# Order of TensorE's work inside a pair of half blocks, and order of the blocks, in a two-stage graph kernel

## The edit

Inside a pair TensorE now does the first half with x, packs the next pair's first half, does the second half with x, packs the next pair's second half, and then both halves with y; before, the first half with y stood between the first half with x and the first packing. The orders of the blocks of rows 2, 3, 5 and 6 are changed, which puts blocks without y at some of the places where upper units are multiplied. The turned y features of a finished row are weighed at the end of pair 6 of the next row and not in pair 7, and ScalarE saves them one to two pieces earlier to match.

```diff
@@ -38,8 +38,8 @@
 
 BIT = 2.0
 
-ORDERS = [[7, 6, 5, 4, 3, 2, 1, 0], [7, 6, 5, 4, 3, 2, 1, 0], [7, 6, 0, 5, 4, 3, 2, 1], [7, 6, 0, 5, 4, 1, 3, 2],
-          [7, 0, 6, 1, 5, 2, 4, 3], [7, 0, 1, 6, 2, 3, 5, 4], [7, 0, 1, 2, 6, 3, 4, 5], [7, 0, 1, 2, 3, 4, 5, 6]]
+ORDERS = [[7, 6, 5, 4, 3, 2, 1, 0], [7, 6, 5, 4, 3, 2, 1, 0], [7, 6, 5, 0, 4, 3, 2, 1], [7, 0, 6, 1, 5, 4, 3, 2],
+          [7, 0, 6, 1, 5, 2, 4, 3], [7, 0, 6, 1, 2, 3, 5, 4], [7, 0, 6, 1, 2, 3, 4, 5], [7, 0, 1, 2, 3, 4, 5, 6]]
 
 
 
@@ -446,6 +446,8 @@
                 for k in range(NB):
                     piece = 4 * (J * NB + k)
                     count(piece)
+                    if J > 0 and k == TURN_PAIR + 2:
+                        save_y_turn(J - 1)
                     if J * NB + k - 3 in UPPER_AT:
                         save_upper(UPPER_AT[J * NB + k - 3])
                     count(piece + 1)
@@ -456,8 +458,6 @@
                         save_x_turn(k + 1)
                     if J > 1 and k == 1:
                         save_y(J - 1, 0)
-                    if J > 0 and k == TURN_PAIR + 2:
-                        save_y_turn(J - 1)
                     count(piece + 3)
                     if J > 1 and k == 1:
                         save_y(J - 1, 1)
@@ -731,10 +731,7 @@
             weigh_x(1)
             for g in range(PAIRS):
                 J, k = divmod(g, NB)
-                lower = ORDERS[J][k] < J
                 multiply_x(J, 2 * k).then_inc(x_summed, 1)
-                if lower:
-                    multiply_y(J, 2 * k).then_inc(y_summed, 1)
                 if g + 1 < PAIRS:
                     pack((g + 1) // NB, 2 * ((g + 1) % NB))
                 if J == 0 and k < NB - 2:
@@ -743,13 +740,14 @@
                     weigh_upper(UPPER_AT[g - 2])
                 if J > 0 and k == TURN_PAIR:
                     turn_y(J - 1)
-                if J > 0 and k == NB - 1:
-                    weigh_y(J - 1)
                 multiply_x(J, 2 * k + 1).then_inc(x_summed, 1)
                 if g + 1 < PAIRS:
                     pack((g + 1) // NB, 2 * ((g + 1) % NB) + 1)
-                if lower:
+                if ORDERS[J][k] < J:
+                    multiply_y(J, 2 * k).then_inc(y_summed, 1)
                     multiply_y(J, 2 * k + 1).then_inc(y_summed, 1)
+                if J > 0 and k == TURN_PAIR + 1:
+                    weigh_y(J - 1)
                 if J == 0 and k < NB - 2:
                     weigh_x(k + 2)
                 if g in UPPER_AT:
```

## What the kernel has to compute

```python
def gnn0(X, adj, W, b):                       # first product: adj @ x
    deg = clip(sum(adj, 1) + 1, 1)
    h = (adj @ X + X) / deg
    out = relu(concat([X, h], 1) @ W + b)
    return out / max(norm(out, 1), 1e-12)

def gnn1(u, adj, W):                          # second and third product
    x = u
    for k in range(2):
        agg = adj @ x
        x = tanh(concat([agg, x], 1) @ W[k])
    return x

y = layernorm(x + gnn0(x, adj, W0, b0))
out = layernorm(y + gnn1(y, adj, W1))
```

## Where the time went without the edit

| what | before |
| --- | --- |
| median of 3 runs (lowest to highest) | 1073.97 us (1073.28 to 1078.83) |
| profiled execution, its span in the trace | 1079.72 us, 1077.9 us |
| PE, DVE, ACT busy | 931.5, 795.0, 571.0 us |
| matrix pieces read | 256 of 1 MB |
| marking one piece (L907) | 1229 ns mean |
| saving a packed pair (L914) | 689 ns mean |
| one of a pair's eight expansions (L930) | 297 ns mean |
| SyncE's DMA issue, waiting for marks (L362) | 515.5 us in total |

### One profiled run, no edit

One profiled execution on the slowest core, in us unless ns is written; L12 is line 12 of the kernel. 1 busy time (PEld: TensorE's weight loads), 2 busy tenths in 40 slices (PEclk: granted clock), 3 DMA queues, 4 the chain that ended last, 5 costly groups with the idle time before them and its releaser, 6 DMA issues. The chain is left out here.

```text
span 1077.9 us, 27254 instructions
## 1 busy us (share of the span) xinstructions
PE 931.5 (86%) x11186; PEld 672.5 (62%) x11186; DVE 795.0 (74%) x2094; ACT 571.0 (53%) x620; POOL 117.9 (11%) x136
## 2 busy tenths in 40 slices
PE   3777676776887888988989999999999999999996
PEld 3777676666676766766767777665666544444443
DVE  3888887887788799789778768877565666666664
ACT  3877777877877867777777776730122100000000
POOL 2000032023007004002000000002000000000001
PEclk9998888988988999999999999999999999999998
DMA  9999999999999999999999989930000000000000
GB/s 337 386 389 407 407 409 407 408 408 403 375 388 380 379 364 407 385 349 390 397 353 388 377 346 355 383 123 1 2 1 1 1 11 10 11 10 11 3 10 21
DMA packets 87597, 274.66 MB, mean 255 GB/s; under 512 B 21937, under 2 KB 21937, under 8 KB 87473
## 3 DMA queue, kind: packets, MB, share of 16 engines
q1 hardware_dynamic: 84928, 272.27, 65.8%
q10 hardware_dynamic: 2544, 0.62, 0.3%
HBM read 270.78 MB, written 2.10 MB: 253 GB/s over the span
## 5 line engine op out<-in xcount | busy, mean ns | idle before, releaser
L413 ACT ACTIVATE signs<-raw 128x2048 uint8<-128x2048 uint32 x256 | 488.9, 1910 | 158.2 <-DMA raw<-in_adj 156.4
L655 PE MATMUL accx<-parts,planes 128*128 128x129 f16 x4096 | 276.9, 229 | 79.6 <-DVE planes L930 79.6
L907 DVE TENSOR_SCALAR marks<-raw 128x2048 uint8<-128x2048 f32 x256 | 305.3, 1229 | 41.1 <-DMA raw<-in_adj 32.8
L655 PEld LDWEIGHTS accx<-parts,planes 128*128 128x128 fp8e4 x4096 | 261.2, 102 | 97.0 <-issue 93.2
L1113 DVE TENSOR_SCALAR ring<-packed 128x256 uint32<-128x256 uint32 (+1 forms) x736 | 147.4, 273 | 43.6 <-PE accx L785 28.9
L602 PE MATMUL ps_pack<-pow,marks 128*128 128x32 bf16 x4096 | 123.1, 177 | 31.8 <-DVE marks L907 30.1
L602 PEld LDWEIGHTS ps_pack<-pow,marks 128*128 128x128 fp8e4 x4096 | 116.8, 96 | 45.6 <-issue 38.7
L930 DVE TENSOR_SCALAR planes<-packed 128x256 uint32<-128x256 uint32 x512 | 114.9, 297 | 8.4 <-DVE packed L914 0.5
L679 PE MATMUL accy<-planes,y_pair 128*128 128x512 fp8e4 x448 | 108.8, 387 | 0.0
L785 PE MATMUL accx<-ring,x_pair 128*128 128x512 fp8e4 x448 | 100.0, 379 | 0.0
L914 DVE CAST packed<-ps_pack 128x512 uint16<-128x512 f32 x64 | 44.1, 689 | 70.3 <-PE ps_pack L602 69.7
(11 more groups left out here) (125 smaller groups left out, 735.2 us busy)
## 6 DMA issues: line engine op xcount, KB each, us to landing
raw<-in_adj SPq DMA_DIRECT2D x256, 1024.0 KB, 9.8
out<-result SPq DMA_DIRECT2D x7, 256.0 KB, 2.6
zpart<-in_x SPq DMA_DIRECT2D x6, 256.0 KB, 12.2
zpart<-in_x ACTq DMA_DIRECT2D x2, 256.0 KB, 11.3
out<-result SPq DMA_DIRECT2D x2, 128.0 KB, 2.1
w_own<-in_L_gnn_W ACTq DMA_DIRECT2D x4, 16.0 KB, 9.6
w_own<-in_L_gnn_W SPq DMA_DIRECT2D x4, 16.0 KB, 9.1
bias<-in_L_gnn_b ACTq DMA_DIRECT2D x1, 32.0 KB, 10.9
```

The lines of the kernel that those rows point to most:

```text
L413: act.activation(signs[:, piece % 2, :], raw[:, piece % SLOTS, :].bitcast(U32), ACT.Sign, accum_out=nonzero[:, piece:piece + 1]).then_inc( ...
L655: mm = pe.matmul(row_products(tile), planes[:, at, a, q * P:(q + 1) * P], parts[:, I * TB + a, 0:PARTS], start=k == 0 and a == 0 and tile ...
L907: dve.tensor_scalar(out_ap.bitcast(U8), raw[:, piece % SLOTS, :], 1.0, 64.0, ALU.is_equal, ALU.mult).then_inc(marked, 1)
```

## Measured

The kernel now needs 2.4% less time.

The changed kernel takes 1050.14 us (median of 4 runs, 1049.54 to 1051.66), against 1076.40 us for the kernel before beside it (1073.28 to 1080.12). The ratio is 0.9759, with a 95% interval of 0.9731 to 0.9787: 26 us faster, and outside the predicted range of 1052 to 1072 us.

A forecast was written before the change was run, and what follows sets the result against it. The prediction took HBM to bound mid-stream, the pack-save-expand loop its later part and TensorE the tail. Stretches of 4.8, 5.8 and about 4.7 us plus about 8 gave near 23 us; half, 12 us, gave 1062 us, range 1052 to 1072.

The forecast's parts named there:

- HBM sets the pace in the middle, the loop holds the slots back later: Mid-stream HBM gives 406 GB/s; from row block 3 the pack, save, expand, multiply loop holds slots back: 384, 379, 375 GB/s.
- The tail gets the same work: The tail after the stream is bound by TensorE and gets the same work as before.
- Both halves with y cover the save and expansion: Two y halves behind the packing cover VectorE's save and expansion; one left a 0.98 us wait for planes.
- The new orders bring some of the 13 us pairs near 11, so that the slots run dry less: New block orders bring some 13 us pairs, with y and an upper unit, near 11, so slots run dry less.
- The most is near 23 us: Largest gain in the stream: three slow stretches plus about 8 us from the stretches before and behind them.
- the prediction's terms for them, 4.8, 5.8 and 4.7: Losses of the three slow stretches against 406 GB/s; the last cut from 6.7 to about 4.7 us by remaining idle time.
- the 8 that were put down for those two: About 8 us more from the stretches before and behind the three slow ones, an estimate by the same rates.
- I take half, because VectorE will set part of the pace: Only 12 us of the most taken, because VectorE, busy 71 to 75 of 88 us, stands in a shorter loop.
- the discount: The halving of the gain to 12 us for VectorE; part of the planes wait was to return as marks wait.

## Afterwards

### Why the direction was right and the size was not

The main cause: both halves with y now stand behind the last packing of a pair, and cover VectorE's save and expansion of the next pair's planes, so that TensorE goes on without a gap. The order inside the pair alone took 1051.30 us against 1076.17 for before; the whole change took 1050.14. With both halves with y put behind the last packing, but the first packing left about as late as before, the kernel took 1058.32 us against 1077.48, so 19 of the 25 us; with the first packing moved forward alone, 1079.36. What makes up the other 6 us is open.

The gap and its end can be read in the rows. The end of a pair with y alone before, on TensorE and then on VectorE (start us, length, instruction, [idle before]):

```profile
571.00 0.95 PE L602 MATMUL ps_pack<-pow,marks 128*128 128x32 bf16 x32
571.80 1.89 PE L679 MATMUL accy<-planes,y_pair 128*128 128x512 fp8e4 x8
574.67 2.00 PE L655 MATMUL accx<-parts,planes 128*128 128x129 f16 x32 [0.98 <-DVE planes L930]
```

```profile
571.99 0.69 DVE L914 CAST packed<-ps_pack 128x512 uint16<-128x512 f32 x1 [1.78 <-PE ps_pack L602]
572.81 1.71 DVE L930 TENSOR_SCALAR planes<-packed 128x256 uint32<-128x256 uint32 x8
```

The planes are done at 574.52 us; TensorE had started its last half with y at 571.80 and finished it 0.98 us before it could start the next pair at 574.67. By the starts the gap was 1.14 us: two halves with y hold TensorE for 3.45 us from start to start (572.60 to 576.05 below), one thus for 1.73, and here 2.87 us passed. With only the order inside the pair changed, VectorE and then TensorE at the same place of the same row:

```profile
572.79 0.69 DVE L912 CAST packed<-ps_pack 128x512 uint16<-128x512 f32 x1 [2.03 <-PE ps_pack L602]
573.61 1.71 DVE L928 TENSOR_SCALAR planes<-packed 128x256 uint32<-128x256 uint32 x8
```

```profile
567.32 2.00 PE L655 MATMUL accx<-parts,planes 128*128 128x129 f16 x32
569.16 0.95 PE L602 MATMUL ps_pack<-pow,marks 128*128 128x32 bf16 x32
569.96 2.00 PE L655 MATMUL accx<-parts,planes 128*128 128x129 f16 x32
571.80 0.95 PE L602 MATMUL ps_pack<-pow,marks 128*128 128x32 bf16 x32
572.60 3.61 PE L679 MATMUL accy<-planes,y_pair 128*128 128x512 fp8e4 x16
576.05 2.00 PE L655 MATMUL accx<-parts,planes 128*128 128x129 f16 x32
```

Save and expansion end at 575.32 us, while TensorE is at y until 576.05. No gap is left, and the pair takes 8.73 us. In the kernel before, the pair's other half with y had been spent ahead of the packings, so nothing was left to fill the gap. TensorE also did not bring a later half with y forward into a wait: in the changed kernel it stood 0.26 us for marks, although both halves with y, whose planes it had just multiplied with x, were next.

```profile
569.58 0.95 PE L602 MATMUL ps_pack<-pow,marks 128*128 128x32 bf16 x32 [0.26 <-DVE marks L905]
570.38 3.61 PE L679 MATMUL accy<-planes,y_pair 128*128 128x512 fp8e4 x16
```

The Trainium skill, in "PSUM — Partial Sum Buffer", section "Engine vs sequencer instructions", says that matmuls start and complete in program order; these rows agree.

The first six pairs of row 6, from start to start of their first matmul with x:

| pair of row 6 | before | order inside the pair alone |
| --- | --- | --- |
| 0, upper unit, no y | 12.28 us | 11.84 us |
| 1, y | 9.87 | 8.72 |
| 2, y and upper unit | 13.10 | 13.28 |
| 3, y | 9.87 | 8.73 |
| 4, upper unit, no y | 10.96 | 10.37 |
| 5, y, features turned | 10.34 | 9.20 |
| sum | 66.42 | 62.14 |

Most of the gain, 3.43 of 4.28 us, sits in the three pairs with y alone, 1.14 to 1.15 us each. Of the 25 pairs with y in rows 3 to 7, seven had an upper unit in the kernel before; 18 times 1.14 are 20.5 us, an estimate from these pairs. The rest of the 25 us was not followed further; of it, the two pairs here with an upper unit and no y gave 0.44 and 0.59 us. The pair of 13 us is not shorter: the upper unit behind its last packing had already covered the save and expansion, and before, too, the pair behind it started without a wait.

Point by point:

- **"HBM sets the pace in the middle, the loop holds the slots back later": right.** The rate after 276 us rose from 375 to 384 GB/s to between 392 and 404, while from 100 to 276 us it was 406 to 408 in both kernels. The Trainium skill, in "Perfetto Trace Analysis", section "Roofline", says that on trn2 a core that is active alone is bounded by its 16 DMA engines at about 435 GB/s; no slice of the stream here went above 409.
- **"The tail gets the same work": right.** It took 345.0 us from the last sum of x to the end in both kernels.
- **"Both halves with y cover the save and expansion": right, and the main cause.** The wait for planes between 276 and 700 us fell from 30.2 to 7.9 us.
- **"The new orders bring some of the 13 us pairs near 11, so that the slots run dry less": not shown as a part of the gain.** Alone the new orders took 1072.36 us against 1076.17, but without them the rest of the change took 1049.92 us, no more than the whole. Long pairs were moved more than shortened: the first six pairs of row 6 sum to 62.1 us with the old order and to 62.9 with the new.
- **"The most is near 23 us": a little low.** The last piece was issued 27.7 us earlier. The three stretches from 364 to 628 us gave 60 GB/s x 88 us = 5.3 MB, which is 13.9 us at 379 GB/s; the prediction's terms for them, 4.8, 5.8 and 4.7, sum to 15.3. The stretch from 276 to 364 us gave 23 GB/s x 88 us = 2.0 MB, or 5.3 us, and what is left of the 27.7, about 8.5 us, lies behind 628 us: 13.8 us in place of the 8 that were put down for those two.
- **"I take half, because VectorE will set part of the pace": the step that failed.** Taking half turned 23 us into 12, and 26 were measured. VectorE's busy time rose to 73.9 to 77.6 of 88 us in the stretches from 276 to 628 us without becoming the limit, and TensorE's wait for marks, the place where the discount had to show, went only from 9.9 us (14 times) to 10.4 us (21 times) between 276 and 700 us. The trace of before could have said so: VectorE itself stood 49.0 us in that stretch waiting for the packing. That was slack, and the changed kernel still had 40.8 us of it.

The weighing that was moved mattered little. VectorE had waited 18.8 us for it at the row ends. With the move alone 4.5 us were left there, for the products with x, but VectorE's wait for the packing rose from 49.0 to 60.0 us, and the kernel took 1073.32 us against 1076.17 before.

### What to carry to other kernels

Where one engine hands work to a second and takes the answer back in a loop, put the hand-over that releases the second engine (here the last of two packings; the first one, moved alone, gained nothing) as early in the first engine's order as its inputs allow, and everything that does not need the answer behind it; the price is read as the gap in front of the first instruction that needs it, times the number of rounds with that gap. Before halving such a gain for a second engine that "may become the limit", look at what that engine waits for: if it waits for the same hand-over, as here for 49.0 us, it has slack. A wait that is taken out elsewhere in the loop may come back at the next step, here 11.0 of 14.3 us, and moving long rounds to other places brought 4 us alone and nothing on top of the main part.

### What was not expected

Alone, the new block orders gave about 4 us and the moved weighing about 3 us; on top of the pair's order the two together gave about 1 us, 1050.14 against 1051.30 us with overlapping ranges. And the first packing, moved forward alone, made the kernel slower by 0.25% (0.09 to 0.42%), though its waits for planes were as before (30.6 us); why was not tried.

Differences of this size are not clear of the granted clock, which varies from run to run. Of the thirteen runs of the kernel before measured beside the kernels with a packing moved, the seven at a mean granted clock of 0.962 or less took 1077.48 to 1079.67 us, and the six at 0.965 or more took 1073.23 to 1074.84. All ten runs with the first packing moved forward were at 0.960 to 0.964, all five with the new orders alone at 0.966 to 0.968.
